# Zero products in TensorE's waits, early loads for the routing stage, and later loads at the start of a two-layer gated cross-attention and expert kernel

## What was changed

A tile of zeros (128 x 512) is made in the context stage and kept. The new function `busy(pe, out, n)` issues n products of zeros by zeros, 128 x 128 by 512 columns, into a PSUM bank that the next real product overwrites. Calls of it stand at the start of every stage but the context one (there they stand ahead of the second block of keys), between the first score tiles of both attentions, and ahead of some projections, of some key products and of the list products of routing. They are 348 products in all. The first loads of routing (context rows, the two parts of the first attention's output, two weights, a bias row and a gate) are moved from routing to the end of SyncE's program in the first attention, after a wait for that stage's stores; their tiles and semaphores live in a space around both stages. GpSimd's first loads of the program now wait until SyncE's four weight loads have landed.

```diff
@@ -178,8 +178,17 @@
 LATER = {}
 
 
+def busy(pe, out, n):
+
+    zeros = LATER["zeros"]
+    for _ in range(n):
+        pe.matmul(out, zeros[:, 0:P], zeros[:], start=True, stop=True, skip_group_check=True)
+
+
 def stage_context(nc, ctx, wk, bk, wv, bv, wkv, mask0, mask1, x, wq, bq, k0s, v0s, k1s, v1s, bias0, bias1, q0s):
     LATER.update(ctx=ctx, wkv=wkv, mask0=mask0, k1s=k1s, v1s=v1s)
+    hold = LATER["hold"] = ExitStack()
+    zeros = LATER["zeros"] = hold.enter_context(nc.sbuf_tensor("zeros", [P, NT], F32R))
     with Space(nc, "c") as sp:
         W = 2 * D
         w_raw = sp.sb("w_raw", [P, KC, W])
@@ -231,7 +240,9 @@
 
             make_identity(pool, sp, ident, made)
             pool.memset(eps[:], EPS).then_inc(made, 1)
+            pool.wait_ge(w_loaded, 16 * 4)
             load_rows(1)
+            pool.memset(zeros[:].bitcast(F32), 0.0).then_inc(made, 1)
             for b in range(B):
                 pool.dma_start(xq[b][:], x[b].rearrange("(s p) d -> p s d", p=P)).then_inc(x_loaded[b], 16)
                 for u in (2 * b + 2, 2 * b + 3):
@@ -294,6 +305,9 @@
 
             def keys(u):
                 i = u % 2
+                if u == 1:
+                    pe.wait_ge(made, 4)
+                    busy(pe, k_ps[1][0][:], 12)
                 pe.wait_ge(t_ready, KC * (3 * (u // 2) + i + 1))
                 if u == 0:
                     pe.wait_ge(w_ready, KC)
@@ -472,6 +486,13 @@
 
...
+
+    LATER[tag] = (nc, tag, heads, dh, q_s, k_s, v_s, o_s, bias_s, null_s, null_kv)
+    if null_kv is not None:
+        attend(*LATER[tag])
+
+
+def attend(nc, tag, heads, dh, q_s, k_s, v_s, o_s, bias_s, null_s=None, null_kv=None, ahead=None):
 
 
 
@@ -783,6 +804,10 @@
                             sync.dma_start(sn[:], null_s[b]).then_inc(sn_loaded, 16)
                     if j % group == 0:
                         load_v(b, j // group)
+            if ahead:
+                for i in range(2):
+                    stored[i].wait(sync, 32 * groups // 2)
+                ahead(sync)
 
         @block.tensor
         def _(pe):
@@ -860,7 +885,10 @@
                 if t % 2 == 0 and (j or t >= 2):
                     weigh(b, j, t - 2)
 
+            busy(pe, o_ps[:], 28 if null else 40)
             for tile in range(6):
+                if tile >= 2:
+                    busy(pe, o_ps[:], 4)
                 scores(0, tile)
             run(pe, slot)
             for t in range(KT - 3, KT):
@@ -1100,12 +1128,35 @@
         LATER[name] = keep.enter_context(nc.sbuf_tensor(f"keep_{name}", shape, dt))
         return LATER[name]
     pos, tile_i, list_i = kept("pos", [P, TOP, NB], I32), kept("tile_i", [P, J], I32), kept("list_i", [P, SB], I32)
+    with Space(nc, "r_first") as early:
+        w_raw, wk_raw = early.sb("w_raw", [P, KC, D]), early.sb("wk_raw", [P, KC, I1])
+        bo_row, g_raw = early.sb("bo_row", [P, D]), early.sb("g_raw", [P, 1])
+        rows0, ot0, ot20 = early.sb("rows0", [P, QT, D]), early.sb("ot0", [P, KC, NT]), early.sb("ot2_0", [P, KC, NT])
+        wo_loaded, wk_loaded, loaded = early.sem("wo_loaded"), early.sem("wk_loaded"), early.sem("loaded")
+        rows_first, o_first = early.sem("rows_first"), early.sem("o_first")
+
+        def ahead(sync):
+            sync.dma_start(rows0[:], ctx[0, 0:NT, :].rearrange("(s p) d -> p s d", p=P)).then_inc(rows_first, 16)
+            for piece, to in enumerate((ot0, ot20)):
+                sync.dma_start(to[:], o0s[0, piece].rearrange("(c p) t -> p c t", p=P)).then_inc(o_first, 16)
+            sync.dma_start(w_raw[:], wo.rearrange("(c p) n -> p c n", p=P)).then_inc(wo_loaded, 16)
+            sync.dma_start(wk_raw[:], wkv[:, 0:I1].rearrange("(c p) n -> p c n", p=P)).then_inc(wk_loaded, 16)
+            sync.dma_start(bo_row[:], row_of(bo, D)).then_inc(loaded, 16)
+            sync.dma_start(g_raw[:], row_of(gate, 2)[:, 0:1]).then_inc(loaded, 16)
+
+        attend(*LATER["a0"], ahead)
+        route(nc, x, o0s, tokens, b1, b2, x1s, bias_s, w_raw, wk_raw, bo_row, g_raw, rows0, ot0, ot20,
+              wo_loaded, wk_loaded, loaded, rows_first, o_first)
+
+
+def route(nc, x, o0s, tokens, b1, b2, x1s, bias_s, w_raw, wk_raw, bo_row, g_raw, rows0, ot0, ot20,
+          wo_loaded, wk_loaded, loaded, rows_first, o_first):
+    ctx, k1s, xns = LATER["ctx"], LATER["k1s"], LATER["xns"]
+    pos, tile_i, list_i = LATER["pos"], LATER["tile_i"], LATER["list_i"]
     with Space(nc, "r") as sp:
-        w_raw = sp.sb("w_raw", [P, KC, D])
         w_hi, w_lo = sp.sb("w_hi", [P, KC, D], F32R), sp.sb("w_lo", [P, KC, D], F32R)
-        wk_raw = sp.sb("wk_raw", [P, KC, I1])
         wk_hi, wk_lo = sp.sb("wk_hi", [P, KC, I1], F32R), sp.sb("wk_lo", [P, KC, I1], F32R)
-        bo_row, tanh_g, g_raw = sp.sb("bo_row", [P, D]), sp.sb("tanh_g", [P, 1]), sp.sb("g_raw", [P, 1])
+        tanh_g = sp.sb("tanh_g", [P, 1])
         eps, ident, ones, tri = (sp.sb("eps", [P, 1]), sp.sb("ident", [P, P]), sp.sb("ones", [P, P]),
                                  sp.sb("tri", [P, P]))
         tok_t = sp.sb("tok_t", [P, KC, E])
...
         KB = I1 // P
@@ -1160,11 +1210,10 @@
         BC = [256 + 64, 256 + 64 + E * HC, 256 + 64 + 2 * E * HC]
         assert QT * E + 2 * NB * E + SB <= NT and BC[2] + KC * E <= NT
 
-        wo_loaded = sp.sem("wo_loaded")
-        loaded, x_loaded, made = sp.sem("loaded"), [sp.sem(f"x_loaded{b}") for b in range(B)], sp.sem("made")
-        o_loaded = [sp.sem(f"o_loaded{i}") for i in range(2)]
+        x_loaded, made = [sp.sem(f"x_loaded{b}") for b in range(B)], sp.sem("made")
+        o_loaded = [o_first, sp.sem("o_loaded1")]
         w_hi_ready, w_ready = sp.sem("w_hi_ready"), sp.sem("w_ready")
-        wk_loaded, wk_hi_ready, wk_ready = sp.sem("wk_loaded"), sp.sem("wk_hi_ready"), sp.sem("wk_ready")
+        wk_hi_ready, wk_ready = sp.sem("wk_hi_ready"), sp.sem("wk_ready")
         o_whole = sp.sem("o_whole")
         o_hi_ready, o_ready, full = sp.sem("o_hi_ready"), sp.sem("o_ready"), sp.sem("full")
         xn_ready, turned, xt_ready = sp.sem("xn_ready"), sp.sem("turned"), sp.sem("xt_ready")
...
         MADE = 14
@@ -1245,12 +1294,6 @@
                 sync.dma_start(xns[b * S:(b + 1) * S, :].rearrange("(s p) d -> p s d", p=P),
                                xn[:, b * QT:(b + 1) * QT, :]).then_inc(stored, 16)
 
-            load_rows(0)
-            load_o(0)
-            sync.dma_start(w_raw[:], wo.rearrange("(c p) n -> p c n", p=P)).then_inc(wo_loaded, 16)
-            sync.dma_start(wk_raw[:], wkv[:, 0:I1].rearrange("(c p) n -> p c n", p=P)).then_inc(wk_loaded, 16)
-            sync.dma_start(bo_row[:], row_of(bo, D)).then_inc(loaded, 16)
-            sync.dma_start(g_raw[:], row_of(gate, 2)[:, 0:1]).then_inc(loaded, 16)
             load_x(0)
             load_o(1)
             sync.dma_start(tok_raw[:], tokens).then_inc(loaded, 16)
@@ -1291,6 +1334,9 @@
             def keys(u):
                 if u == 0:
                     pe.wait_ge(wk_ready, KC)
+                if u and u % 2 == 0:
+                    pe.wait_ge(u_lo, UN * u + KC - RB + 1)
+                    busy(pe, ring[(UN * u + KC) % RB][:], 8)
                 pe.wait_ge(u_lo, UN * u + KC)
                 for j in range(KB):
                     n = UN * u + KC + j
@@ -1300,9 +1346,10 @@
                              ).then_inc(u_full, 1)
 
             def project(b):
-                pe.wait_ge(o_ready, b + 1)
                 if b:
                     pe.wait_ge(x1_ready, b)
+                    busy(pe, bank[0][:].rearrange("p a n -> p (a n)"), 8)
+                pe.wait_ge(o_ready, b + 1)
                 for s in range(QT):
                     ins = product3(pe, bank[s // 2][:, s % 2, :],
                                    [((ot_hi[:, c, s * P:(s + 1) * P], ot_lo[:, c, s * P:(s + 1) * P]),
@@ -1326,8 +1373,11 @@
                                         start=(c == 0), stop=(c == KC - 1))
                 ins.then_inc(scored, 1)
 
+            first_bank = bank[0][:].rearrange("p a n -> p (a n)")
+            busy(pe, first_bank, 5)
             pe.wait_ge(made, 5)
             turn_context(0)
+            busy(pe, first_bank, 10)
             pe.wait_ge(w_ready, KC)
             project(0)
             pe.wait_ge(loaded, 16 * 5)
@@ -1357,6 +1407,8 @@
             flat = both[:].rearrange("p t e -> p (t e)")
             pe.matmul(tot_ps, ones[:], flat, start=True, stop=True)
             pe.matmul(rank_ps, tri[:], flat, start=True, stop=True).then_inc(counted, 1)
+            pe.wait_ge(x1_ready, B)
+            busy(pe, bank[0][:].rearrange("p a n -> p (a n)"), 36)
             for n in range(TOP * NB):
                 if n % 4 == 0:
                     pe.wait_ge(marked, n // 4 + 1)
@@ -1814,7 +1866,10 @@
                 third_layer(r, k)
                 second_layer(nr, nk, 0)
 
+            first_bank = l1_ps[0][:].rearrange("p a n -> p (a n)")
+            busy(pe, first_bank, 24)
             turn_rows(0, 0)
+            busy(pe, first_bank, 8)
```

(13 more changed lines are left out.)

## The computation

```python
x = x + tanh(g_xattn[0]) * L0_xattn(layernorm(x), ctx_1024, ctx_1024, mask_ik1, wq, bq, wk, bk, wv, bv, wo, bo)   # 16 heads of 16
x = x + tanh(g_ffn[0]) * L0_ffn(layernorm(x), expert_tokens, W1, b1, W2, b2, W3, b3)     # 8 experts, top 2, hidden 1024
x = x + tanh(g_xattn[1]) * L1_xattn(x, ctx_1024, mask_bf1, gamma, w_q, w_kv, null_kv, w_out, out_gamma)   # 8 heads of 64
x = x + tanh(g_ffn[1]) * L1_ffn(x, Wg, bg, We, be)                                       # 8 experts by argmax
```

## Baseline

| | before |
|---|---|
| times of the runs | 2457.39, 2460.63, 2463.63 us |
| profiled execution, its own time | 2449.81 us |
| span of the profile | 2448.1 us |
| mean granted clock of TensorE | 0.938 |
| TensorE busy | 2162.1 us (88%) |
| VectorE busy | 1806.7 us (74%) |
| ScalarE busy | 1570.7 us (64%) |
| GpSimd busy | 460.6 us (19%) |
| granted clock, 0 to 60 us (context) | 0.94 |
| 60 to 120 us (into the first attention) | 0.77 |
| 780 to 840 us (start of routing) | 0.76 |
| 900 to 960 us (end of routing, start of experts) | 0.63 |
| 1650 to 1710 us (start of gather) | 0.81 |
| 1770 to 1830 us (into the second attention) | 0.80 |
| 2200 to 2260 us (into the last stage) | 0.74 |
| 2260 to 2320 us (last stage) | 0.72 |

### One profiled run, no edit

How to read it: one execution, slowest core, us unless ns; L and a number is a source line. 1 busy time by engine, 2 the same in 40 slices (tenths; PEclk the granted TensorE clock), 3 DMA queues, 4 the chain that set the end, 5 groups by cost and what they waited for, 6 DMA issues and landing times. The chain is left out here.

```text
span 2448.1 us, 46729 instructions
## 1 busy us (share of the span) xinstructions
PE 2162.1 (88%) x13572; PEld 1864.8 (76%) x13572; DVE 1806.7 (74%) x3313; ACT 1570.7 (64%) x2815; POOL 460.6 (19%) x518
## 2 busy tenths in 40 slices
PE   7599899899996767999999999987869999994898
PEld 6488687687785656999999999986757777773676
DVE  5799899899996567767767767644458777884565
ACT  3399799798895325667666666643358787883343
POOL 1230030210000102000100100005023243333243
PEclk9799999999998887999999999998889999997798
DMA  7621221212113855756656666728465455445100
GB/s 252 230 73 40 65 73 48 70 47 61 43 39 100 266 189 204 246 206 233 239 205 237 234 217 233 248 88 271 173 170 130 109 129 123 125 102 190 49 18 18
DMA packets 228354, 354.59 MB, mean 145 GB/s; under 512 B 79095, under 2 KB 137100, under 8 KB 228158
## 3 DMA queue, kind: packets, MB, share of 16 engines
q1 hardware_dynamic: 211246, 310.97, 39.6%
q0 software_dynamic: 9232, 28.83, 3.6%
q10 hardware_dynamic: 7680, 12.59, 2.1%
HBM read 271.34 MB, written 76.62 MB: 142 GB/s over the span
## 5 line engine op out<-in xcount | busy, mean ns | idle before, releaser
L1002 DVE TENSOR_TENSOR a_pt_lo<-a_t,a_pt_hi 128x512 fp32r<-128x512 f32 x768 | 501.5, 685 | 100.2 <-ACT a_pt_hi L896 79.6
L896 ACT ACTIVATE a_pt_hi<-a_t 128x512 fp32r<-128x512 f32 x768 | 432.5, 599 | 129.6 <-PE a_t L816 73.5
L816 PE MATMUL a_t<-a_ident,a_p 128*128 128x128 f32 x3072 | 430.0, 279 | 31.9 <-DVE a_pt_lo L1002 30.7
L889 ACT ACTIVATE a_p<-a_s,a_nmax 128x1024 f32<-128x1024 f32 x384 | 429.1, 1118 | 44.5 <-DVE a_nmax L994 34.5
L816 PEld LDWEIGHTS a_t<-a_ident,a_p 128*128 128x128 f32 x3072 | 357.4, 141 | 119.2 <-DVE a_pt_lo L1002 48.8
L1938 DVE TENSOR_TENSOR e_w_lo<-e_raw,e_w_hi 128x1024 fp32r<-128x1024 f32 x276 | 325.1, 1229 | 35.1 <-ACT e_w_hi L1833 34.5
L829 PE MATMUL a_o<-a_pt_hi,a_vz 128*128 128x512 f32 x768 | 339.4, 442 | 10.2 <-issue 7.2
L994 DVE CUSTOM_DVE_ANT_0 a_s<-a_s,a_bias 128x1024 f32<-128x1024 f32 x256 | 313.0, 1223 | 4.1 <-PE a_s L805 2.6
L805 PE MATMUL a_s<-a_ks,a_qs 128*128 128x512 f32 x768 | 270.5, 407 | 43.9 <-DMA a_ks<-k0s 20.2
L830 PE MATMUL a_o<-a_pt_lo,a_vz 128*128 128x512 f32 x768 | 304.4, 396 | 0.0
L1833 ACT ACTIVATE e_w_hi<-e_raw 128x1024 fp32r<-128x1024 f32 x276 | 276.8, 1087 | 25.8 <-DMA e_raw<-in_L_ffn_W_dram 12.7
(11 more groups left out here) (394 smaller groups left out, 4225.2 us busy)
## 6 DMA issues: line engine op xcount, KB each, us to landing
e_raw<-in_L_ffn_W_dram SPq DMA_DIRECT2D x276, 512.0 KB, 5.6
a_ks<-k1s SPq DMA_DIRECT2D x64, 256.0 KB
a_ks<-k0s SPq DMA_DIRECT2D x192, 64.0 KB
k1s<-r_k_hi SPq DMA_DIRECT2D x8, 1024.0 KB, 4.3
k1s<-r_k_lo SPq DMA_DIRECT2D x8, 1024.0 KB, 7.0
v1s<-g_v_st SPq DMA_DIRECT2D x8, 1024.0 KB, 5.6
a_qs<-q1s SPq DMA_DIRECT2D x64, 128.0 KB
a_kl<-k1s SPq DMA_DIRECT2D x32, 256.0 KB
```

The source lines that it names most:

```text
L816: ins = pe.transpose(t_ps[t % 2][:, u * P:(u + 1) * P], p[j % NP][:, u, t * P:(t + 1) * P], ident[:])
L889: act.activation(p[j % NP][:, t, :], s_ps[t % 2][:], ACT.Exp, bias=nmax[:, jb, t:t + 1], scale=-1.0, accum_out=sums[:, jb, t:t + 1]).then_ ...
L896: act.activation(pt_hi[t % NB4][:], t_ps[t % 2][:], ACT.Copy).then_inc(hi_moved.sem, 1)
L1002: dve.tensor_tensor(pt_lo[t % NB4][:], t_ps[t % 2][:], pt_hi[t % NB4][:].bitcast(F32), ALU.subtract).then_inc(lo_moved.sem, 1)
```

## Timing with the edit

Change in run time: -1.2%.

The changed kernel takes 2428.39 us (median of 4 runs, 2425.47 to 2436.26) against 2459.01 us (2455.96 to 2463.63) for the kernel before: a ratio of 0.9879, with a 95% interval of 0.985 to 0.9908. The profiled execution took 2425.47 us (span 2423.7 us) against 2449.81 us.

The account below looks back on a forecast made before the run. Stage starts were taken as bound by a serial chain of loads, splits and products, with TensorE at its lower clock. Terms summed to 37 us, of which 31 were taken: 2430 us, range 2410 to 2452.

Parts of the forecast that it names:

- TensorE's clock in the routing stage: Routing: some seven projections and key products run half cold; zero products should let them find the higher clock, winning 10 us.
- The start of the program: Context stage: 2 us from the higher clock, and about 2 us from weights landing earlier.
- holding GpSimd's loads: Start of program: weights should land earlier, against a wait of 3.80 us before their split; about 2 us.
- The step on routing's early loads: Routing's start: SyncE still issues them after the last stores, winning about 1 us; an added end barrier makes it 0.
- The terms for the other stages: Higher clock on the path: first attention 4 us, experts 4, gather 5, second attention 3, last stage 7.
- Its fill was said to fit a wait of 20.21 us: First attention: its 40 zero products take at most 17.2 us cold and fit the wait of 20.21 us.
- The way that was named for a slower outcome: All 348 zero products at 0.43 us, six long fills overrunning by 5 us each: 2490 us; slower had chance 0.06.

## Afterwards

### Why the prediction came out right, and which of its terms did not

**The main cause, as forecast: TensorE's clock in the routing stage.** The change makes the kernel 30.6 us faster (2459.01 to 2428.39 us, ratio 0.9879). The largest part, 11 us in the two traces, is the body of routing, from the first projection to the count products: 111.76 us at a mean granted clock of 0.87 before, 100.69 us at 0.97 after. With the zero products of routing taken out of the changed kernel, and all else kept, this stretch took 115.25 us at 0.84, and the kernel 2443.93 us (ratio to before 0.9943, interval 0.9921 to 0.9965), so that 0.0064 of the time, about 16 us, was lost again (the two intervals leave 9 us either way open). Behind waits of some 3 us for a low part the key products ran at 1.2 GHz (granted clock 0.50), beginning 0.43 us apart; with 8 zero products in such a wait they run at 2.4 GHz (1.00) and begin 0.24 us apart. The forecast put 10 us on this term. A rule of the Trainium skill bears on it (TensorE: Matmul & The Clock Gate, Terms): the loss is the throttled time times the share of the clock that is missing. By it, as an estimate, 111.76 us at a mean of 0.87 hold 29 us at half clock and lose 14.5 us, and 100.69 us at 0.97 still lose 3.0 us, so that 11.5 us were to be won; the traces agree, with 11.1 us. For the changed kernel without routing's zero products (115.25 us at 0.84) it gives 15.4 us more than with them; 14.6 us were measured.

**The start of the program was mis-sized: 4 us forecast, 7.1 us measured.** The forecast gave 2 us to the clock and 2 us to holding GpSimd's loads. The split of the first weights begins at 7.83 us and not at 11.66 us, the stage ends at 84.12 us and not at 91.23 us, and with the moved loads alone the stage ended 4.5 us sooner (86.71 against 91.23 us); with the zero products alone 2.5 us sooner (88.74 us). Taking eleven later loads of 512 KB out of the way of the first weights was worth twice what was put on it.

**The step on routing's early loads failed.** It said that SyncE issues them after the last stores of the first attention, so that they win about 1 us and an added barrier takes it back. They were issued at 734 us, 39 us before the stage, since the wait ahead of them counts the stores of the first of four batches alone, the only ones that they read. From the last stores to the first projection 16.1 us became 11.8 us, and 10.5 us in both runs with the loads and without zero products there: 4.3 us won, and 1.3 us more but for the fill. The added barrier costs 0.4 us (1.89 to 2.26 us between the list of rows and the first gather of the experts).

**The terms for the other stages failed but one: 23 us were forecast for the first attention (4), experts (4), gather (5), the second attention (3) and the last stage (7).** A kernel with the moved loads and zero products in the context and routing stages alone, 111 of 348, has the same ratio as the whole change (0.9879, 0.985 to 0.9908). The two intervals leave about 10 us either way open, which rules out 23 us but not a few. What the traces show, stage by stage:
- First attention: nothing was won. Its fill was said to fit a wait of 20.21 us. But that wait begins with the end of the stage before; the fill can only start after the barrier and the identity, 11.3 us behind the last split, and its 40 products take 10.7 us. The first scores came 22.0 us after the last split, against 19.5 us before. They ran faster, and the first product that weighs values came 34.6 to 35.7 us after the split in the three traces with 40 zero products, and 34.9 to 35.4 us in the four without: the higher clock paid back what the fill had cost. With 30 products it came at 33.1 us, but the last store of the first batch was issued 199.8 us behind the split as in the changed kernel and the kernel before.
- Experts: lost. The fill runs mostly at the lower clock and outlasts its wait: 13.7 us from the first gather of rows to the first low part of a weight, 11.0 us before, 9.8 us with 12 products for 24. From the list of rows to the last store the stage took 720.6 to 723.4 us in the three traces with 24 products, and 715.8 to 719.7 us in the five with 12 or none.
- Gather: not shown. It took 136.7 to 140.4 us in the four traces with zero products in it and 137.1 to 144.8 us in the four without, so that its own spread hides 5 us.
- Second attention: won, about as forecast. There the data came 0.4 to 1.6 us after the end of the fill, and the first product that weighs values came 29.7 to 30.7 us behind the last null scores of gather with zero products, in four traces, and 31.9 to 33.4 us without, in four others: 2.3 us in the mean, where 3 had been put.
- Last stage: nothing to speak of. The fill ends 7 us before the work it is meant for, and that work runs at 0.50 as before: 12.7 us from the first transposition to the first expert product in both. A longer fill reached it at 1.00 and shortened this step by 1.5 us, for the clock fell again within it.

The gain of the second attention and the loss of the experts are of one size, which fits the unchanged ratio without both. The kernel with shorter fills at the first attention and the experts and a longer one in the last stage had that ratio too (0.9879, 0.9841 to 0.9918), so that the price of the overruns in the whole time is not shown.

**Why the total was right all the same.** Of the 37 us summed, some 20 were not there; the context stage and routing brought 22 us in the two traces (7.1 + 4.3 + 11.1 - 0.4) where 14 had been put, and 24 us against a second trace of before (8.2 + 3.8 + 12.6 - 0.4). The 31 us forecast and the 30.6 us measured agree partly by compensation, which is luck. What makes up the rest of the 30.6 us stays open: the zero products alone won 11 us and the loads alone 9 us, and the 9 us that their sum lacks lie within the intervals of the runs. The way that was named for a slower outcome, fills that overrun by 5 us each, was seen at two fills with half that size (2.5 us at the first attention, 2.7 us at the experts).

### What to carry to other kernels

Fill a wait of TensorE with zero products where the work behind it is limited by TensorE itself and the wait is short and recurs: in this kernel 111 products in two stages gave what 348 in all of them gave, within the 0.4% that the runs can tell. Measure the room for a fill from the moment at which the engine can issue it, not from the end of its last work, and let it end just when the data come; too long it delays the work, too short the clock has fallen again. Before costing a moved load, read which count its wait asks for.

### What the runs showed of the hardware that was not expected

The fill ahead of routing's list did not hold the clock through the thin work behind it. After its 36 zero products, the list products (four every 1.62 us) began at a granted clock of 1.00 (893.8 to 897 us) and then ran at the lower clock again (0.51 from 897 to 907 us):

```profile
894.09 0.62 PE L1415 MATMUL r_misc<-r_at_high,r_at_low 128*128 128x40 f32 x4 [0.86 <-DVE r_at_high L1612]
895.71 0.62 PE L1415 MATMUL r_misc<-r_at_high,r_at_low 128*128 128x40 f32 x4 [1.00 <-DVE r_at_high L1612]
897.33 1.04 PE L1415 MATMUL r_misc<-r_at_high,r_at_low 128*128 128x40 f32 x4 [1.00 <-DVE r_at_high L1612]
```

It cost nothing there, since the pace is VectorE's (24.6 us with and without the fill). And the last stage has two rhythms in one and the same program: from its first expert product to the last result the kernel before took 160.6 us in one trace and 156.3 us in the other, the granted clock of the second 20 us being 0.83 in the first and 0.99 in the second. Of six traces with some part of the change, five took 156.2 to 156.8 us and one 160.3 us. A few us of such a stage are no evidence for a change made elsewhere.
